# Turning weight items on VectorE instead of TensorE in a cross-attention and FFN kernel

**Profile.** The page is one execution under the profiler, slowest core; times in us unless marked ns, Lnnn a source line. Parts: engine busy times, 40 slices in busy tenths (PEclk is TensorE's granted clock), DMA queues, the critical chain, the costliest instruction groups (busy, mean ns, idle before and its releaser), DMA issues.

```text
span 1075.3 us, 21125 instructions
## 1 busy us (share of the span) xinstructions
PE 1035.5 (96%) x7196; PEld 874.0 (81%) x7196; DVE 720.8 (67%) x1080; ACT 510.1 (47%) x934; POOL 557.3 (52%) x440
## 2 busy tenths in 40 slices
PE   6989999999999999999999978899999999999998
PEld 6987888888888888888888866677888888888887
DVE  7947657658567676576676745887766666666654
ACT  4533664655656546556465555752333333333321
POOL 3333765755757656657476577354534433434321
PEclk9999999999999999999999997999999999999999
DMA  9686265365372662654644655341111111111000
GB/s 277 217 234 180 60 178 161 83 173 141 106 208 83 166 174 62 172 143 117 169 128 133 171 158 157 101 160 59 59 60 59 59 59 59 59 59 59 20 20 20
DMA packets 92861, 127.97 MB, mean 119 GB/s; under 512 B 13584, under 2 KB 52880, under 8 KB 92816
## 3 DMA queue, kind: packets, MB, share of 16 engines
q1 hardware_dynamic: 91456, 125.29, 40.6%
q10 hardware_dynamic: 1360, 2.08, 0.7%
HBM read 63.26 MB, written 26.97 MB: 84 GB/s over the span
## 4 chain that ended last, share of the span: by engine, by line
PE 84%; DVE 4%; ACT 2%; issue 1%; DMA 1%; SPq 1%; POOL 1%; POOLq 0%; ACTq 0%; DVEq 0%
PE max_banks L1269 9%; PE side_bank L230 8%; PE side_bank L232 8%; PE side_bank L231 8%; PE score_bank L1290 8%; PE side_bank L1435 7%; PE gu_banks L230 5%; PE gu_banks L231 5%; PE gu_banks L232 5%; PE d_bank L230 3%; PE d_bank L232 3%; PE d_bank L231 3%; PE side_bank L1447 2%; PE t_bank L1901 2%; PE side_bank L1407 1%
## 5 line engine op out<-in xcount | busy, mean ns | idle before, releaser
L1148 DVE TENSOR_REDUCE mx<-max_banks 112x1 f32<-112x752 f32 x256 | 231.8, 936 | 93.5 <-PE max_banks L1269 93.3
L1077 ACT ACTIVATE probs<-score_bank 125x448 f32<-125x448 f32 x384 | 203.5, 542 | 79.9 <-PE score_bank L1290 76.6
L954 POOL TENSOR_TENSOR half_sum<-probs 125x448 f32<-125x448 f32 x94 | 108.3, 1152 | 70.8 <-ACT probs L1077 70.1
L958 POOL TENSOR_TENSOR half_sum<-half_sum,probs 125x448 f32<-125x448 f32 x94 | 108.1, 1150 | 9.6 <-ACT probs L1077 1.1
L282 POOL TENSOR_TENSOR code_h<-raw_buf,ninv_h 128x1408 f32<-128x1408 f32 (+2 forms) x16 | 36.7, 2293 | 111.0 <-DVE ninv_h L273 111.0
L230 PE MATMUL side_bank<-ctx_buf,early_w 128*128 128x376 f32 (+1 forms) x256 | 89.6, 350 | 1.8 <-PEq L327 1.8
L232 PE MATMUL side_bank<-ctx_buf,early_w 128*128 128x376 f32 (+1 forms) x256 | 86.8, 339 | 0.0
L231 PE MATMUL side_bank<-ctx_buf,early_w 128*128 128x376 f32 (+1 forms) x256 | 86.5, 338 | 0.0
L230 PE MATMUL side_bank<-early_w,ctx_buf 128*125 128x512 f32 (+1 forms) x200 | 80.4, 402 | 2.2 <-DVE att_lo L172 2.2
L1435 PE MATMUL side_bank<-probs,v_sb 125*32 125x224 f32 x1536 | 82.2, 364 | 0.0
L1290 PEld LDWEIGHTS score_bank<-qstack,ks_buf 98*125 98x125 f32 x384 | 69.2, 190 | 14.9 <-ACT probs L1077 6.4
(11 more groups left out here) (173 smaller groups left out, 2661.9 us busy)
## 6 DMA issues: line engine op xcount, KB each, us to landing
raw_buf<-ctxT SPq DMA_DIRECT2D x8, 1500.0 KB, 7.1
late_kstack<-kT_hi SPq DMA_DIRECT2D x128, 93.8 KB, 2.2
ks_buf<-kT_hi SPq DMA_DIRECT2D x124, 93.8 KB, 2.8
qstack<-q_s SPq DMA_DIRECT2D x96, 112.0 KB, 2.5
wt<-w_items SPq DMA_DIRECT2D x8, 1024.0 KB, 6.2
w_s<-w_T SPq DMA_DIRECT2D x32, 256.0 KB, 2.1
late_kstack<-kT_lo SPq DMA_DIRECT2D x64, 93.8 KB, 2.2
ks_buf<-kT_lo SPq DMA_DIRECT2D x62, 93.8 KB, 2.6
```

The lines of the kernel that those rows point to most:

```text
L954: nc.gpsimd.tensor_tensor(two, probs[:, h, 0:2 * SQ], probs[:, h, 2 * SQ:4 * SQ], ALU.add).then_inc(pool_added, 1)
L958: nc.gpsimd.tensor_tensor(two, two, probs[:, h, 4 * SQ:6 * SQ], ALU.add).then_inc(sums_ready, 1)
L1077: nc.scalar.activation(probs[:, h, 2 * cp * SQ:2 * (cp + 1) * SQ], score_banks[(HALF * h + cp) % 2][0:CH, 0:2 * SQ], ACT.Exp, scale=SCORE_ ...
L1148: nc.vector.reduce_max(mx[:, 2 * h + t:2 * h + t + 1], max_banks[0:QT, t, :, 0:KH], AX.XY).then_inc(max_ready, 1)
```

**Timings so far.**

| | before |
|---|---|
| time, median of 3 runs | 1078.52 us (1077.09 to 1079.12) |
| profiled execution, its span | 1077.13 us, 1075.3 us |
| TensorE busy, weight loads | 96%, 81% of the span |
| VectorE busy | 67% |
| ScalarE busy | 47% |
| GpSimd busy | 52% |
| 32 turned items: ScalarE copy to `w_T`, median each | 597 ns |
| 128 transposes of items (L1407), median each | 272 ns |

**Computes.**

```python
# x [8, 224, 512], ctx [8, 750, 512], 16 heads of 32
x = x + attention(layernorm(x), ctx, ctx, wq, bq, wk, bk, wv, bv, wo, bo)
h = layernorm(x)
gate, y = fp4_linear(h, w_gate), fp4_linear(h, w_up)       # weights [1408, 512]
x = x + fp4_linear(silu(gate) * y, w_down)                 # weights [512, 1408]

def fp4_linear(x, w):      # both quantised to FP4 values in blocks of 16 along k
    return einsum("bsk,nk->bsn", fp4_quant_dequant(x), fp4_quant_dequant(w))
```

**Modification.** VectorE's transpose turns each 32x32 block of a tile in its place. The host lays the items out so that, after it, a whole 128x128 transpose has been done. The four TensorE transposes, the PSUM bank and the ScalarE copy of each item are replaced by one VectorE instruction. In the last batch the load of the first weight groups moves behind the stores of two items, the maxima of the second unit come earlier, and the low part of weight group 0 moves from the end of the third unit into the fourth.

```diff
+                if b == 5:                                    # prepare, VectorE
+                    dve.wait_ge(quant.value_ready, 1)
+                    nc.vector.transpose(w_T[:, :], item[:, :]).then_inc(item_copied, 1)
...
+def items_turned(g, last):
+    return ((), range(4) if last else range(2), () if last else range(2, 4), ())[g]
...
-              1: [("T", 0), ("T", 1), ("K", 0), ("K", 1)],
-              2: [("T", 2), ("T", 3), ("K", 0), ("K", 1)],
+              1: [("K", 0), ("K", 1)],
+              2: [("K", 0), ("K", 1)],
...
-        pieces = {1: [("T", 0), ("T", 1), ("T", 2), ("T", 3)], 2: [("O", 0)], 3: [("O", 1), ("Y", 0)]}[g]
+        pieces = {1: [], 2: [("O", 0)], 3: [("O", 1), ("Y", 0)]}[g]
...
-            if c < 2 - h % 2 or last and g == 2:
+            if c < 2 - h % 2 or last and g in (1, 2):
                 main += maxima[:1]
...
-            if (h, c) == ((HG - 2, 1) if last and g == 2 else (HG - 1, 1)) and next_unit:
+            if (h, c) == ((HG - 2, 1) if last and g in (1, 2) else (HG - 1, 1)) and next_unit:
                 main.append(("turn",))
...
-                    elif last and g == 1:                      # SyncE
-                        load_early_weights(0, 2)
-                    for n, k in enumerate(k for kind, k in plans[g, last][1] if kind == "T"):
+                    for n, k in enumerate(items_turned(g, last)):
+                        if last and k == 2:
+                            load_early_weights(0, 2)
                         sp.wait_ge(wT_ready, b * W_BATCH + k + 1 if last else v[g]["wT"][n])
...
+                            if last and g == 1 and (h, cp) == (2, 2):   # ScalarE
+                                attention_hi(nc, act, s, 0)
...
-                                wait(act, wT_stored[k % 2], b * 32 + 16 * (k // 2))
-                                nc.scalar.activation(
-                                    w_T[:, k % 2],
-                                    side_banks[side(g, n, last)][:, :].rearrange("p (c q) -> p c q", c=KC),
-                                    ACT.Copy).then_inc(wT_ready, 1)
-                                if last and k == W_BATCH - 1:
-                                    attention_hi(nc, act, s, 0)
...
+            def turn_item(b, k):                               # VectorE
+                dve.wait_ge(quant.value_ready, b * W_BATCH + (k + 1))
+                wait(dve, wT_stored[k % 2], b * 32 + 16 * (k // 2))
+                nc.vector.transpose(w_T[:, k % 2, :], wt[:, k, :]).then_inc(wT_ready, 1)
...
+                        elif op == "scores" and items_turned(g, last) and at[1] == 1:
+                            if at[0] < len(items_turned(g, last)):
+                                turn_item(b, items_turned(g, last)[at[0]])
                         elif op == "scores" and last and g == G - 1:
+                            if at == [1, 2]:
+                                split_weights(0)
...
                         quant.scales(dve, Y_ITEM, 0, s.y, D)
-                        split_weights(0)
...
-                                pe.wait_ge(quant.value_ready, b * W_BATCH + (k + 1))    # TensorE
-                                for c in range(KC):
-                                    last_mm = nc.tensor.transpose(
-                                        side_banks[bank][:, c * P:(c + 1) * P],
-                                        wt[:, k, c * P:(c + 1) * P], identity[:, :])
...
+    w_items = w_items.reshape(W_ITEMS, 4, P // 4, KC, 4, P // 4).transpose(0, 4, 2, 3, 1, 5).reshape(
+        W_ITEMS, P, D)
```

More of the change, by code:

```diff
@@ L335, in prepare @@
         qst_hi, qst_lo = sb("qst_hi", [P, 2, G, SQ], F32R), sb("qst_lo", [P, 2, G, SQ], F32R)
-        item, w_T = wt[:, 0, :], wt[:, 1, :].rearrange("p (c q) -> p c q", c=KC)
+        item, w_T = wt[:, 0, :], wt[:, 1, :]
         wraw_kv, wraw_q = sb("wraw_kv", [P, 2, KC, D]), sb("wraw_q", [P, KC, D])
@@ L347, in prepare @@
         q_banks = [ctx.enter_context(nc.psum_tensor(f"q_bank{i}", [P, 512], F32)) for i in range(4)]
-        w_bank = ctx.enter_context(nc.psum_tensor("w_bank", [P, 512], F32))
         identity_ready, stack_ready = sem("identity_ready0"), sem("stack_ready")
@@ L360, in prepare @@
         q_done, q_hi_ready, q_lo_ready = sem("q_done"), sem("q_hi_ready"), sem("q_lo_ready")
-        item_loaded, item_T, item_copied = sem("item_loaded0"), sem("item_T0"), sem("item_copied0")
+        item_loaded, item_copied = sem("item_loaded0"), sem("item_copied0")
         first_ctx_loaded = sem("first_ctx_loaded")
@@ L395, in _ @@
                     sp.wait_ge(item_copied, 1)
-                    sp.dma_start(w_s[0], w_T[:, :, :]).then_inc(item_stored, 16)
+                    sp.dma_start(w_s[0].rearrange("p c q -> p (c q)"), w_T[:, :]).then_inc(item_stored, 16)
                 for first, end in [(0, G)] if b < B - 1 else [(0, G - 1), (G - 1, G)]:
@@ L470, in _ @@
                     x_hi(b + 1)
[L471 to L474, removed]
                 for g in range(G):
@@ L574, in _ @@
                     turn_x(b + 1)
-                if b == B - 1:
-                    pe.wait_ge(quant.value_ready, 1)
-                    for c in range(KC):
-                        last = nc.tensor.transpose(w_bank[:, c * P:(c + 1) * P], item[:, c * P:(c + 1) * P],
-                                                   identity[:, :])
-                    last.then_inc(item_T, 1)
                 pe.wait_ge(xT_lo_ready, 2 * b + 2)
@@ L604, in has_early @@
     return not last or g + 2 < G
+def items_turned(g, last):
+    return ((), range(4) if last else range(2), () if last else range(2, 4), ())[g]
 def unit_plan(g, last):
     pieces = {0: [("K", 0), ("V", 0), ("K", 1), ("V", 1), ("V", 2), ("V", 3), ("V", 4), ("V", 5)],
-              1: [("T", 0), ("T", 1), ("K", 0), ("K", 1)],
-              2: [("T", 2), ("T", 3), ("K", 0), ("K", 1)],
+              1: [("K", 0), ("K", 1)],
+              2: [("K", 0), ("K", 1)],
               3: [("K", 0), ("K", 1)]}[g]
     if last and g > 0:
-        pieces = {1: [("T", 0), ("T", 1), ("T", 2), ("T", 3)], 2: [("O", 0)], 3: [("O", 1), ("Y", 0)]}[g]
+        pieces = {1: [], 2: [("O", 0)], 3: [("O", 1), ("Y", 0)]}[g]
     next_unit = not (last and g == G - 1)
     fills = [("fill", n, kind, k, quarter) for n, (kind, k) in enumerate(pieces)
-             for quarter in range(1 if kind in "TY" else KC)]
+             for quarter in range(1 if kind == "Y" else KC)]
     maxima = [("max", h, t) for h in range(HG) for t in range(2)][EARLY:] if next_unit else []
@@ L687, in attend @@
         recips = s.att_r[:, :, :].rearrange("p c q -> p (c q)")[:, 0:EARLY_SUMS // HEAD_ROWS]
-        w_T = sb("w_T1", [P, 2, KC, P])
+        w_T = sb("w_T1", [P, 2, 512])
         quant = Quantiser(nc, sb, sem, "w", 512, 2)
@@ L890, in batch @@
                         load_early()
-                    elif last and g == 1:
-                        load_early_weights(0, 2)
-                    for n, k in enumerate(k for kind, k in plans[g, last][1] if kind == "T"):
+                    for n, k in enumerate(items_turned(g, last)):
+                        if last and k == 2:
+                            load_early_weights(0, 2)
                         sp.wait_ge(wT_ready, b * W_BATCH + k + 1 if last else v[g]["wT"][n])
-                        sp.dma_start(w_s[bass.ds(b * W_BATCH + (k + 1), 1)].rearrange("n p c q -> p (n c) q"),
-                                     w_T[:, k % 2]).then_inc(wT_stored[k % 2], 16)
+                        sp.dma_start(w_s[bass.ds(b * W_BATCH + (k + 1), 1)].rearrange("n p c q -> p (n c q)"),
+                                     w_T[:, k % 2, :]).then_inc(wT_stored[k % 2], 16)
                     if with_k and g == 0:
@@ L1089, in batch @@
                                 turned_hi(nc, act, s, 0, side_banks[side(g, n, last)], s.yT_hi[:, :, :])
-                            if kind in "OY" or kind != "T" and quarter < KC - 1:
+                            if kind in "OY" or quarter < KC - 1:
                                 continue
                             act.wait_ge(piece_done, piece_number(b, g, n, last) + 1)
-                            if kind == "T":
-                                wait(act, wT_stored[k % 2], b * 32 + 16 * (k // 2))
-                                nc.scalar.activation(
-                                    w_T[:, k % 2],
-                                    side_banks[side(g, n, last)][:, :].rearrange("p (c q) -> p c q", c=KC),
-                                    ACT.Copy).then_inc(wT_ready, 1)
-                                if last and k == W_BATCH - 1:
-                                    attention_hi(nc, act, s, 0)
-                            elif kind == "K":
+                            if kind == "K":
                                 if k == 0:
@@ L1357, in batch @@
                     left[1 - before] = ((k_split, b * (2 * G) + 2 * AHEAD), (v_ready, b * NCH + NCH),
```

(11 more changed lines are left out.)

**Outcome.** The kernel now needs 1.1% less time.

| | before | after |
|---|---|---|
| median, 4 runs each | 1078.82 us (1077.09 to 1081.49) | 1065.99 us (1064.77 to 1068.45) |
| profiled execution, its span | 1077.13 us, 1075.3 us | 1065.91 us, 1064.1 us |

The ratio is 0.989, 95% interval 0.9872 to 0.9908: faster by about 1.1%.

A forecast was written before the change was run, and what follows sets the result against it. The prediction took TensorE to bound the kernel in the attention stage, where the change acts. Gains of 8.4 + 4.8 + 1.2 + 0.4 = 14.8 us, less about 1 us for clock, gave 1064.7 us, range 1059.5 to 1070.5.

The forecast's parts named there:

- Two units a batch each lose 0.60 us, 8.4 us in all: Seven batches before the last: each unit with two items shortens by about 0.60 us, to an itemless unit's length; 8.4 us.
- VectorE does the turning for nothing: Units with two items: two VectorE passes of about 0.57 us each fit in its gaps, so nothing is charged.
- The way to a slower kernel: 28 VectorE transposes delay maxima TensorE awaits, 0.7 us each: 19.6 us against 14.8, about 1083 us; chance of slower 0.03.
- The last batch's second unit gets 4.8 us back, and GpSimd's sums are the limit: ScalarE's 5.14 us store wait goes; GpSimd's eight sums at 1.14 us end near 646.3, the unit near 647.2, not 652.1.
- The low part moved in the fourth unit gives 1.2 us: Last batch's last unit: moving the 2.28 us pass from ahead of attention's low part, awaited 2.22 us by TensorE, gives 1.2 us.
- the lateness of ScalarE that the forecast allowed for: Last unit of the last batch: ScalarE may be late too, so 1.2 us is counted against TensorE's wait of 2.22 us.
- The first item gives 0.4 us: The first weight item: turning it on VectorE gives 0.4 us, stated without working.
- A lower clock costs 1 us: In the thinned units a lower clock takes back about 1 us of the 14.8 us sum.

**Why the prediction held, and which of its terms were mis-sized.**

The main cause is that TensorE set the pace of the seven earlier batches and lost work there. With its transposes put back, results unused, and everything else as after, the kernel took 1071.9 us instead of 1066.0, and the seven batches took 480.16 us, against 480.05 before and 473.88 after. A second cause is the new order of work in the last batch, which became 4.98 us shorter. The forecast was 1064.7 us in 1059.5 to 1070.5; 1065.99 was measured. Its sum of 14.8 us, less 1 us, was larger than the 11.2 us between the profiled executions. That the forecast lies only 1.3 us from the median is in part luck: the gains that it names came to 10.7 us, 4.1 us less than their sum, and the 1 us taken off for the clock and 0.55 us gained in a unit for which nothing was forecast made up for some of that.

- *Two units a batch each lose 0.60 us, 8.4 us in all.* The mechanism is right, the size is not: 6.17 us. The third unit lost 0.62 us, but the second 0.33 us, for GpSimd's sums became its limit. With the last of those sums cut short the second unit fell from 14.04 to 13.74 us, so they held back 0.30 us. The step that failed is the transfer of one unit's gap to the other: in the second unit GpSimd starts its sums only after 3.60 us of splitting the next context, and that was not looked at.
- *VectorE does the turning for nothing.* Right. A transpose took 0.70 us, not 0.57, and two per unit left a unit at 13.91 us beside 13.88 us for a unit that has none. The way to a slower kernel, transposes ahead of the maxima that TensorE waits for, did not occur.
- *The last batch's second unit gets 4.8 us back, and GpSimd's sums are the limit.* The limit was named rightly, the size was 3.32 us. The eight sums took from 630.86 to 641.55, 10.69 us, and not eight times 1.14 us: one took 2.30 us beside VectorE's pass for the attention's low part (638.61, 0.68 us), and the starts lie further apart than the durations. Before, that pass came after the sums; the new order brings it among them, which the forecast did not see. With TensorE's transposes put back in the earlier batches, the last batch being the same, that sum took 1.60 us, the eight sums 9.98 us and the unit 16.85 us. No run kept the pass away from the sums. Moving the load alone, with the items still turned on TensorE, gave 18.05 us instead of 20.91, so most of this unit's gain needed no new way of turning, though the last batch as a whole became only 1.68 us shorter by it. Of the last 0.46 us, 0.35 us lie behind the sums, where TensorE's sum products ran at a lower granted clock in that run (1.34 us at 0.66, against 0.96 us at 1.00).
- *The low part moved in the fourth unit gives 1.2 us.* It gave 1.09 us; with it put back TensorE again waited 2.22 us and the unit took 16.98 us instead of 15.68. The gain is less than the wait because TensorE's earlier wait for ScalarE's exponentials grew from 0.93 to 1.59 us, the lateness of ScalarE that the forecast allowed for; with that wait at 0.83 us, in the run with TensorE's transposes put back in the earlier batches, the unit took 15.04 us.
- *The first item gives 0.4 us.* No working was given for this, and no run settles it. The first unit ends at 120.87 us instead of 120.96, but in three other kernels that turn this item on VectorE in the same way it ended at 119.32 to 121.48 us, and in one that turns it on TensorE at 119.76 us.
- *A lower clock costs 1 us.* No such cost showed between these two executions: the mean granted clock over the last batch was 0.91 of full speed after and 0.88 before. It was lower in the second unit (0.71 instead of 0.76), whose end GpSimd set, and higher in the third (0.89 instead of 0.79), which became 0.55 us shorter. That 0.55 us is not explained and did not repeat: the third unit took 18.26 us with TensorE's transposes put back in the earlier batches and 17.48 us with one of GpSimd's sums cut short, at granted clocks of 0.81 and 0.80, against 16.64 us before.

**What to carry to other kernels.**

Work that an engine with gaps can do for the engine that never rests is worth the latter's time, and a stretch of the same trace that already lacks the work tells its size better than instruction durations do (eight transposes of 0.27 us each were worth 0.62 us); but check in each stretch which engine is next in line, since here GpSimd held back 0.30 of some 0.63 us in the second unit of each batch. A store that another engine waits for should not be queued behind a large load: moving one load was worth 2.86 us of its unit and 1.68 us of its batch. When work is moved, look at what then runs side by side: a sum on GpSimd took 2.30 us instead of 1.14 us where a VectorE pass came to lie beside it. A pass that nothing needs yet should not stand ahead of one that TensorE waits for.

**What the runs showed of the hardware that was not expected.**

A GpSimd pass over 128x512 that took 1.06 us in the kernel after took 3.03 us when, with the low part of weight group 0 back in its old place, it began 0.16 us after a VectorE pass of 2.28 us over two SBUF inputs. VectorE's next pass beside it, the attention's low part, took 1.54 us; the same pass of the other half took 0.68 us in the kernel before, with nothing on GpSimd. A GpSimd sum of 1.13 us took 2.30 us when such a VectorE pass of 0.68 us began 0.63 us after it, and 1.60 us when the pass had begun 0.11 us before it. The Trainium skill, "SBUF — State Buffer", section "Who interferes with whom", states that a VectorE instruction with two SBUF inputs contends with a GpSimd instruction that reads SBUF, and that one with a single SBUF input outside the two-port modes does not. The traces agree on both: during VectorE's transposes, which have one input, GpSimd's sums kept their length, as in these rows of the timeline of the kernel after:

```profile
341.65 0.69 DVE L1145 STREAM_TRANSPOSE w_T<-wt 128x512 f32<-128x512 f32 x1
...
342.04 1.15 POOL L955 TENSOR_TENSOR half_sum<-half_sum,probs 125x448 f32<-125x448 f32 x1
```

That is a reason why the new work cost GpSimd, which was about to become the limit, nothing.
